# The scan stretch of a graph-network kernel: the stores of running sums issued by ScalarE instead of SyncE

## The diff under test

The stores of the running sums leave SyncE's program. ScalarE issues them on its own queue: behind the copy that fills `sum_out` it waits until that copy has signalled its end, issues the store, and goes on to the next ReLU. The wait for the last stores goes to ScalarE as well. SyncE keeps the loads.

```diff
@@ sync @@
-                def store_sums(t, k):
-                    sp.wait_ge(s_uc, chunk(t, k))
-                    sp.dma_start(sum_table[1:EP // 2 + 1, :].rearrange("(c p k) d -> c p (k d)", p=P, k=J // 2)[t * 4 + k],
-                                 sum_out[k % 2]).then_inc(s_us[k % 2], 16)
                 def turn(t, ks):
                     for k in ks:
                         if left(t, k) >= 4:
...
                             load_z(sp, t * 4 + (k + 4), k)
                             sp.wait_ge(s_m, chunk(t, k))
                             load_go(sp, t * 4 + (k + 4), k)
-                        if k > 0:
-                            store_sums(t, k - 1)
-                        elif not (isinstance(t, int) and t == 0):
-                            store_sums(t - 1, 3)
...
-                store_sums(TURNS, LEFT - 1)
-                for b in range(2):
-                    sp.wait_ge(s_us[b], 16 * (C // 2))
@@ scalar @@
+                def store_sums(t, k):
+                    act.wait_ge(s_uc, chunk(t, k))
+                    act.dma_start(sum_table[1:EP // 2 + 1, :].rearrange("(c p k) d -> c p (k d)", p=P, k=J // 2)[t * 4 + k],
+                                  sum_out[k % 2]).then_inc(s_us[k % 2], 16)
+
                 def turn(t, ks):
                     for k in ks:
                         if left(t, k) >= 2:
                             rectified(*following(t, k, 2))
                         copied(t, k)
+                        store_sums(t, k)
...
                 in_fours(act, turn)
+                for b in range(2):
+                    act.wait_ge(s_us[b], 16 * (C // 2))
```

## The computation

```python
def _mlp(h, W1, b1, g1, be1, W2, b2):
    h = h @ W1 + b1
    h = jax.nn.relu(_bn(h, g1, be1))        # batch norm over all edges
    return h @ W2 + b2
row, col = (edge_index[0], edge_index[1])
out = jnp.concatenate([x[row], edge_attr], axis=1)
out = _mlp(out, W1a, b1a, g1a, be1a, W2a, b2a)
out = jax.ops.segment_sum(out, col, num_segments=x.shape[0])
out = jnp.concatenate([x, out], axis=1)
return _mlp(out, W1b, b1b, g1b, be1b, W2b, b2b)
```

## Where the time went without the edit

| | before |
|---|---|
| median of 3 runs | 4856.38 us |
| lowest and highest run | 4855.4 and 4856.88 us |
| the profiled execution, its own time | 4854.16 us |
| its span in the trace | 4852.4 us |
| stores to `sum_table` (L1224), first to last issue | 4198.5 to 4661.2 us, 98 of them |
| TensorE clock granted, 4200 to 4600 us | 0.50 |
| DMA share, 4200:4300 / 4300:4400 / 4400:4500 / 4500:4600 | 1.00 / 0.94 / 0.90 / 0.91 |

### Profiler output for the unedited kernel

One profiled execution on the slowest core, in us unless ns is written; L12 is line 12 of the kernel. 1 busy time (PEld: TensorE's weight loads), 2 busy tenths in 40 slices (PEclk: granted clock), 3 DMA queues, 4 the chain that ended last, 5 costly groups with the idle time before them and its releaser, 6 DMA issues. The chain is left out here.

```text
span 4852.4 us, 51224 instructions
## 1 busy us (share of the span) xinstructions
PE 2718.0 (56%) x13018; PEld 1777.0 (37%) x13018; DVE 2251.1 (46%) x6941; ACT 1625.4 (33%) x3301; POOL 3264.6 (67%) x3445
## 2 busy tenths in 40 slices
PE   4344444444444444305777777777777777566657
PEld 3344334433333444202333333333333333333335
DVE  6666666666666666562222222222222222578842
ACT  4222222223333222222333333333333333466643
POOL 3777777777777777677777777777777777540043
PEclk7666666666666666557888888888888888655567
DMA  3222222222222222224444444444444444699931
GB/s 81 61 57 55 54 53 53 53 53 54 53 53 53 53 53 54 56 47 106 130 130 130 130 134 135 134 132 132 131 130 130 130 130 130 243 364 328 326 140 52
DMA packets 412981, 549.21 MB, mean 113 GB/s; under 512 B 292001, under 2 KB 292834, under 8 KB 387744
## 3 DMA queue, kind: packets, MB, share of 16 engines
q1 hardware_dynamic: 302832, 428.95, 27.2%
q0 software_dynamic: 109824, 120.01, 11.9%
q10 hardware_dynamic: 304, 0.03, 0.0%
HBM read 280.11 MB, written 268.62 MB: 113 GB/s over the span
## 5 line engine op out<-in xcount | busy, mean ns | idle before, releaser
L272 POOL DMA_INDIRECT work<-node_table,idx x1568 | 1484.4, 947 | 540.6 <-issue 464.1
L272 POOL DMA_INDIRECT big<-h_table,idx x1568 | 1482.8, 946 | 494.9 <-issue 472.4
L705 PE MATMUL banks<-tgt_n,big 128*128 128x98 f32 x3136 | 619.2, 388 | 897.9 <-ACT big L570 897.9
L1138 DVE BATCH_NORM_STATS2 work<-banks 128x512 f32 (+1 forms) x392 | 273.8, 698 | 1445.2 <-PE banks L1034 1445.1
L705 PEld LDWEIGHTS banks<-tgt_n,big 128*128 128x128 f32 x3136 | 602.8, 300 | 914.8 <-ACT big L570 914.8
L1087 ACT COPY big<-banks 128x512 f32<-128x512 f32 x392 | 404.7, 1032 | 802.0 <-PE banks L1038 800.1
L1025 PE MATMUL banks<-ident,big 128*128 128x128 f32 x1568 | 280.8, 322 | 655.0 <-DMA big<-h_table,idx 654.6
L654 DVE SCALAR_TENSOR_TENSOR work<-work,expo 128x65 f32<-128x65 f32 x1568 | 453.8, 289 | 75.0 <-ACT work L581 1.7
L1025 PEld LDWEIGHTS banks<-ident,big 128*128 128x128 f32 x1568 | 203.2, 162 | 759.7 <-DMA big<-h_table,idx 641.1
L576 ACT ACTIVATE expo<-expd 128x32 f32<-128x32 f32 x98 | 22.5, 229 | 1364.5 <-DVE expd L642 1364.5
L1034 PE MATMUL banks<-big,w1a 128*128 128x512 f32 x784 | 456.6, 667 | 11.1 <-ACT big L1082 11.1
(11 more groups left out here) (226 smaller groups left out, 3129.0 us busy)
## 6 DMA issues: line engine op xcount, KB each, us to landing
z_store<-big SPq DMA_DIRECT2D x98, 1024.0 KB, 4.1
big<-z_store SPq DMA_DIRECT2D x98, 1024.0 KB
att_sums<-work SPq DMA_DIRECT2D x98, 528.0 KB
even_table<-work SPq DMA_DIRECT2D x98, 512.0 KB, 5.2
sum_table<-work SPq DMA_DIRECT2D x98, 512.0 KB, 4.4
big<-in_edge_attr_dram SPq DMA_DIRECT2D x97, 512.0 KB
work<-node_table,idx POOLq DMA_INDIRECT x1568
big<-h_table,idx POOLq DMA_INDIRECT x1568
```

What stands on the lines that cost most here:

```text
L272: nc.gpsimd.indirect_dma_start(tile, None, table_, bass.IndirectOffsetOnAxis(ap=idx[b][:, i:i + 1], axis=0)).then_inc(signal, 16)
L705: last = nc.tensor.matmul(scores_of(j), hot_t[:, j * P:(j + 1) * P], tgt_n[:, :], start=True, stop=True)
L1138: nc.vector.bn_stats(bn[:, n(q)], bank[2 + q % 2][:, :]).then_inc(s_zb[b], 1)
```

## A guess before measuring

The prediction took a two-chunk ring of waits to bind the scan stretch. The ReLU's start moving from 0.91 to 1.76 us adds 0.85 us a round, about 41 us over 49 rounds: 4896 us, range 4878 to 4916 us.

## On the chip

Change in run time: +0.99%.

| | before | after |
|---|---|---|
| median | 4855.89 us (4 runs) | 4904.02 us (4 runs) |
| lowest and highest | 4855.29 and 4856.88 us | 4901.69 and 4906.54 us |
| ratio to before, 95% interval | | 1.0099 (1.0082 to 1.0117) |
| profiled execution, its span | 4854.16, 4852.4 us | 4906.54, 4904.8 us |
| first to last copy of the scan stretch | 4197.4 to 4660.1 us | 4199.2 to 4710.0 us |

The kernel became 48.1 us slower. All of it lies in the scan stretch: from its first copy to its last it took 462.7 us before and takes 510.8 us after, which is 9.54 and 10.53 us for a round of two chunks (48.5 rounds). TensorE's granted clock from 4200 to 4600 us is 0.50 (1.2 of 2.4 GHz) in both.

What follows compares the result with a forecast made beforehand.

Steps and rivals of the forecast that it cites:

- What binds the stretch: Scan stretch: no engine is full; a ring of waits spanning two chunks binds, about 9.6 us a round.
- The gap between copy and ReLU: ScalarE, store between copy and ReLU: ReLU starts 1.76 instead of 0.91 us after copy's start, 0.85 us a round, about 41 us.
- It stays so where VectorE also normalizes node rows: Scan stretch, 4400 to 4640 us: the ring still binds there, as all 50 additions wait for a ReLU.
- The issue itself: ScalarE, after the wait for the copy's end: issuing the store takes 0.36 us.
- The DMA engines, about 0.9 busy, move the same bytes over a longer time and don't bind: DMA engines during the scan stretch: same bytes over a longer time, so they do not bind.
- The strongest way to the other side: SyncE issues z loads about 3 us earlier; if late loads held the first 100 us and ScalarE's issue is nearly free, near 4850 us.

## Review

### Why the prediction was right, but for one step

The forecast was 4896 us (4878 to 4916), slower; measured were 4904.02 against 4855.89 us, 48.1 us more. The main cause is a gap on ScalarE: the ReLU that begins the next round now starts 1.65 instead of 0.91 us behind the start of the copy, and a kernel with this gap alone lost 41.4 us.

- **What binds the stretch**: a ring of waits over two chunks, ReLU, addition, scan, masks, transposes, copy, next ReLU, of 9.6 us a round. Right. The stretch took 9.54 us a round before and 10.53 after, and the whole difference between the kernels, 48 us, lies in it.
- **The gap between copy and ReLU, 0.85 us a round, 41 us in all**: right in kind, and this is the main cause. ScalarE now has to wait for the end of its copy, which the ReLU used to overlap, and to issue the store, before the ReLU that begins the next round. With such a gap alone, made by a wait and an issue of 8 KB of a constant, and the large stores left with SyncE, the kernel took 4898.85 against 4857.48 us, 41.4 us of loss. A wait for the copy's end alone, put into the kernel before, cost 14 us (4871.84 against 4857.72). The size was a little off: the ReLU starts 1.65 us behind the copy's start, not 1.76, so the gap is 0.74 us and the sum 0.74 x 49 = 36 us. That the kernel with the gap alone lost the forecast's 41 us is partly luck: in its trace the stretch grew by 39.0 us, about 37 from the gap.
- **"It stays so where VectorE also normalizes node rows"**: true of the kernel before, where all 50 additions between 4400 and 4640 us waited for a ReLU, but not quite of the changed one: there 37 did, and 6 waited for VectorE's own work on the node rows. In the kernel with the gap alone 14 additions of the stretch did so and most started about 0.4 us late, which fits the 2 us beyond the gap; no run shows it by itself.
- **The issue itself**: taken from SyncE's row as 0.36 us; on ScalarE's queue it took 0.34. The store is issued 1.18 us behind the start of a copy of 1.01 us, so the signal takes 0.17 us (0.19 forecast), and 1.65 - 1.18 - 0.34 = 0.13 us are left until the ReLU starts, where 0.2 had been estimated.
- **"The DMA engines, about 0.9 busy, move the same bytes over a longer time and don't bind"**: this step failed. The bytes were the same, but the order was not. On SyncE's queue each z load of 1 MB was issued behind the 512 KB store; once the stores have a queue of their own the loads are issued earlier, mostly ahead of the store. The store's landing went from 4.4 to 7.2 us in the median, and 12 copies waited for it, 25.3 us in total. With the store issued one instruction later, under the running ReLU, and the loads still early, the kernel took 4876.48 against 4857.72 us, 19 us more, with 29 such waits; with the loads issued behind the store as well it took 4858.22 against 4857.48 us (ratio 1.0003, interval 0.9993 to 1.0012), with 2 such waits. The Trainium skill ("DMA: Bandwidth & Descriptors", Queues, rings and completion order) says that each DMA engine takes turns between the queues that have work for it, one packet at a time; by that rule a store on a second queue shares with a load that is under way, and the traces' landings of 7.4 us with the load about 1.5 us ahead, and of 6.6 us with it 0.2 us behind, agree.
- **The strongest way to the other side**, earlier z loads as a gain: they came 2.2 us earlier (0.17 instead of 2.36 us behind the end of their addition, in the median; about 3 had been said), but no instruction of the stretch had waited for one before. What the waits show of them is the harm to the stores alone.

The two costs don't add up: 41 us for the gap alone and 19 us for the landing alone would be 60, and both together cost 48. A longer round leaves a store more time to land: copies waited 67.7 us for stores in rounds of 9.9 us, and 25.3 us in rounds of 10.5 us. So the gap carries most of the 48 us, and the landing what is left, some 7 us by the medians (48.1 - 41.4) and 9 us by the stretches of the two traces (510.8 - 501.7). That rest is not firm, for the intervals of the two kernels, 1.0070 to 1.0104 with the gap alone and 1.0082 to 1.0117 with both, overlap. So the forecast came near with two errors that partly cancel: a gap taken 5 us too long in all, and a late landing that it put at nothing.

### What to carry to other kernels

Before a DMA issue is moved to a compute engine, ask whether that engine's next instruction begins the next round of the chain that binds: a wait for its own last result takes away an overlap, and wait and issue are paid in every round (0.74 us here, 49 times). One place later, under an instruction that is long and already running, the same issue cost nothing that a trace shows: the ReLU started 0.91 us behind the start of the copy, as before. A store that leaves a shared queue also loses its place ahead of the loads, so compare its landing with the time until its buffer is wanted again.

### What the runs showed of the hardware

- ScalarE started the ReLU 0.91 us behind the start of a copy that took 1.01 us, so 0.10 us before the copy's end. With a wait for that copy between them it was 1.14 us, and with wait and issue 1.65 us.
- A store of 512 KB landed in 4.4 us (median) ahead of a 1 MB load issued 0.6 us later on the same queue, in 6.6 us on a second queue with the load issued 0.2 us later, and in 7.4 us there with the load issued about 1.5 us earlier. How much of the step from 4.4 to 6.6 us is the second queue and how much the closer load stays open, for no run changed one without the other. The Trainium skill ("DMA: Bandwidth & Descriptors", Issuing engines are not separate DMA queues) states that issuing from several engines saves no more than the time on the sequencer, since all DMAs end up on the same 16 engines. The runs agree: with the second queue and nothing else lost the kernel took 4858.22 against 4857.48 us.
